# Attention with a pair of heads per attend matmul, and sums and normalising for two groups at once

## What was changed

An attend is 4 matmuls a group instead of 8: the weights are the 74 columns of a pair of heads, the moving side the values of both heads for both images (68 columns). The result has 74 rows (head of the pair, token), and in each row also the products with the other head's values. `sums` takes two groups at once and multiplies the reciprocals with `image_of`, which zeroes those of the other head; `normalised` takes two groups at once. `turn_back` is a matmul with `head_rows` (two stacked identities), which adds the two row halves, in place of a transpose. The copy of the turned probabilities of group 2 goes from VectorE to ScalarE, the second half of `proj_c` from ScalarE to GpSimd; a constant is made on GpSimd; some PSUM banks and the order of a few steps differ.

```diff
--- before.py
+++ after.py
@@ -135,8 +135,9 @@
         shifted = sb("shifted", [TT, QN, QW])
         probs = sb("probs", [TT, QN, PAIRS, 2, T])
         probsT = sb("probsT", [128, QN, PAIRS, TT])
-        ysum_r = sb("ysum_r", [T, QN, 2 * PAIRS, 2])
-        y = sb("y", [T, TILES, 2, D])
+        ysum_r = sb("ysum_r", [TT, QN, 2 * PAIRS * 2])
+        y = sb("y", [TT, DT, TILES, 2, 2 * PAIRS, DH])
+        head_rows = sb("head_rows", [TT, T])
         yT = sb("yT", [128, DT, N])
         h2 = sb("h2", [128, DT, N])
         xc2 = sb("xc2", [128, DT, N])
@@ -171,8 +172,8 @@
         ps = ctx.enter_context(nc.psum_tensor("ps", [128, 8, 512], F32))
 
         WARM, VEC_MEAN, EMB, VAR = 4, 2, (0, 1), 5
-        K_PS, Q_PS, S_PS, V_PS, ALPHA_P = (6, 2), (7, 3), slice(4, 8), (0, 1), 2
-        PT_PS, Y_PS, YT_PS, H2_MEAN = (3, 0, 3, 4), (1, 6, 7, 5), (1, 0, 6, 7), 4
+        K_PS, Q_PS, S_PS, V_PS, ALPHA_P = (6, 2), (7, 3), slice(4, 8), (1, 0), 2
+        PT_PS, Y_PS, YT_PS, H2_MEAN = (3, 1, 3, 4), (0, 1, 6, 7), (1, 0, 6, 7), 4
         XC2, VAR2, LOGITS, COMBT = (2, 3), 5, 5, 4
         U_RING, ACC, W_RING = (1, 0, 6, 7), (2, 3), (5, 4, 6, 7)
 
@@ -201,7 +202,7 @@
         q_even_done, q_odd_done, key_b0_done, key_b1_done = sems("q_even_done q_odd_done key_b0_done key_b1_done")
         vx_done = [sem(f"vx_done{n}") for n in range(TILES)]
         s_ps, max_done, shift_done, exp_done = sems("s_ps max_done shift_done exp_done")
-        pT_ps, pT_done, pT2_done, y_ps, ysum_done, y_done = sems("pT_ps pT_done pT2_done y_ps ysum_done y_done")
+        pT_ps, pT_done, y_ps, ysum_done, y_done, head_rows_done = sems("pT_ps pT_done y_ps ysum_done y_done head_rows_done")
         yT_ps, yT0_done, yT1_done = sems("yT_ps yT0_done yT1_done")
 
         wp_abs_done, wp_abs_sum_done, alpha_p_ps = sems("wp_abs_done wp_abs_sum_done alpha_p_ps")
@@ -305,6 +306,7 @@
                                      base=0, pattern=[[-T, 2]], channel_multiplier=1))
             const(pool.affine_select(out=image_of[:], in_=image_of[:], compare_op=ALU.is_ge, fill=0.0,
                                      base=T - 1, pattern=[[T, 2]], channel_multiplier=-1))
+            pool.tensor_tensor(head_rows[:], ident[0:TT, 0:T], ident[0:TT, T:TT], ALU.add).then_inc(head_rows_done, 1)
             pool.wait_ge(rows_cleared, 1)
             for i in range(2):
                 const(pool.tensor_copy(vx[0:TT, :, :, i, DH].rearrange("p n h -> p (n h)"),
@@ -373,8 +375,10 @@
                 pool.wait_ge(ld_x[i], 16)
             mean_steps(pool.tensor_tensor(mean_products[:], xT[:], minus_mean[:, :, None].to_broadcast([128, KT, NPATCH]),
                                           ALU.mult), 1)
-            pool.wait_ge(proj_over0_done, 1)
-            pool.tensor_scalar(proj_c[:, 0], proj_over[:, 0], -float(D), minus_proj[:, 0:1], ALU.mult, ALU.add).then_inc(proj_c0_done, 1)
+            for kt in range(DT):
+                pool.wait_ge((proj_over0_done, proj_over1_done)[kt], 1)
+                pool.tensor_scalar(proj_c[:, kt], proj_over[:, kt], -float(D), minus_proj[:, kt:kt + 1],
+                                   ALU.mult, ALU.add).then_inc((proj_c0_done, proj_c1_done)[kt], 1)
             mean_steps(pool.tensor_tensor(mean_products[:, 0:HALF], mean_products[:, 0:HALF], mean_products[:, HALF:KT],
                                           ALU.add), 2)
             for k in range(HALF):
@@ -500,8 +504,9 @@
             turned(0)
             turned(1)
             exponentials(2)
+            magnitude_mean(1)
             exponentials(3)
-            magnitude_mean(1)
+            turned(2)
             turned(3)
             magnitude_mean(0)
 
@@ -512,8 +517,6 @@
                 act.activation(yT[:, kt, 0:TT], ps[:, YT_PS[TILES * kt], 0:TT], ACT.Identity,
                                scale=alpha_v[:, kt:kt + 1], bias=vec[:, BV, kt:kt + 1]).then_inc((yT0_done, yT1_done)[kt], 1)
 
-            act.wait_ge(proj_over1_done, 1)
-            act.activation(proj_c[:, 1], proj_over[:, 1], ACT.Identity, scale=-float(D), bias=minus_proj[:, 1:2]).then_inc(proj_c1_done, 1)
             for kt in range(DT):
                 output(kt)
 
@@ -651,30 +654,29 @@
                                          accum_out=minus_proj[:, kt:kt + 1]).then_inc((proj_over0_done, proj_over1_done)[kt], 1)
 
 
-            def sums(q):
-                dve.wait_ge(y_ps, q + 1)
-                Y = ps[0:T, Y_PS[q], 0:2 * PAIRS * 2 * VC].rearrange("p (h i v) -> p h i v", i=2, v=VC)
-                dve.reciprocal(ysum_r[:, q], Y[:, :, :, DH]).then_inc(ysum_done, 1)
-
-            def normalised(q):
-                mt, n = divmod(q, TILES)
-                dve.wait_ge(ysum_done, q + 1)
-                Y = ps[0:T, Y_PS[q], 0:2 * PAIRS * 2 * VC].rearrange("p (h i v) -> p h i v", i=2, v=VC)
-                dve.tensor_tensor(y[:, n].rearrange("p i (m h d) -> p m h i d", m=DT, d=DH)[:, mt], Y[:, :, :, 0:DH],
-                                  ysum_r[:, q, :, :, None].to_broadcast([T, 2 * PAIRS, 2, DH]), ALU.mult).then_inc(y_done, 1)
-
+            def attended(mt):
+                first, last = Y_PS[TILES * mt], Y_PS[TILES * mt + 1]
+                return ps[0:TT, first:last + 1:last - first, 0:2 * PAIRS * 2 * VC].rearrange("p n (g v) -> p n g v", v=VC)
+
+            def sums(mt):
+                dve.wait_ge(y_ps, TILES * (mt + 1))
+                dve.reciprocal(ysum_r[:, TILES * mt:TILES * (mt + 1)], attended(mt)[:, :, :, DH]).then_inc(ysum_done, 1)
+                dve.wait_ge(ysum_done, 2 * mt + 1)
+                own = ysum_r[:, TILES * mt:TILES * (mt + 1)].rearrange("p n (i r a) -> p (n i r) a", i=2, a=2)
+                dve.tensor_tensor(own, own, image_of[:, None, :].to_broadcast([TT, TILES * 2 * PAIRS, 2]),
+                                  ALU.mult).then_inc(ysum_done, 1)
+
+            def normalised(mt):
+                dve.wait_ge(ysum_done, 2 * (mt + 1))
+                dve.tensor_tensor(y[:, mt].rearrange("p n i h d -> p n (i h) d"), attended(mt)[:, :, :, 0:DH],
+                                  ysum_r[:, TILES * mt:TILES * (mt + 1), :, None].to_broadcast([TT, TILES, 4 * PAIRS, DH]),
+                                  ALU.mult).then_inc(y_done, 1)
+
+            projection(0)
             projection(1)
-            dve.wait_ge(pT_ps, 3)
-            dve.tensor_copy(probsT[0:TT, 2].rearrange("p r t -> p (r t)"), ps[0:TT, PT_PS[2], 0:PAIRS * TT]).then_inc(pT2_done, 1)
-            projection(0)
-            sums(0)
-            sums(1)
-            normalised(0)
-            normalised(1)
-            sums(2)
-            normalised(2)
-            sums(3)
-            normalised(3)
+            for mt in range(DT):
+                sums(mt)
+                normalised(mt)
 
             def output(kt):
                 dve.wait_ge((alpha_v0_done, alpha_v1_done)[kt], 1)
@@ -915,20 +917,20 @@
 
 
                 mt, n = divmod(q, TILES)
-                pe.wait_ge(*((pT_done, q + 1), (pT_done, q + 1), (pT2_done, 1), (pT_done, q))[q])
-                for hd in range(2 * PAIRS):
-                    r, a = divmod(hd, 2)
-                    mm = pe.matmul(ps[0:T, Y_PS[q], hd * 2 * VC:(hd + 1) * 2 * VC], probsT[:, q, r, a * T:(a + 1) * T],
-                                   vx[:, n, mt * 2 * PAIRS + hd].rearrange("p i v -> p (i v)"), start=True, stop=True)
+                pe.wait_ge(pT_done, q + 1)
+                for r in range(PAIRS):
+                    hd = mt * 2 * PAIRS + 2 * r
+                    Y = ps[0:TT, Y_PS[q], 0:4 * PAIRS * VC].rearrange("p (i h v) -> p i h v", i=2, v=VC)
+                    mm = pe.matmul(Y[:, :, 2 * r:2 * r + 2], probsT[:, q, r],
+                                   vx[:, n, hd:hd + 2].rearrange("p a i v -> p i a v"), start=True, stop=True)
                 mm.then_inc(y_ps, 1)
 
             def turn_back(q):
 
                 mt, n = divmod(q, TILES)
-                pe.wait_ge(y_done, q + 1)
+                pe.wait_ge(y_done, mt + 1)
                 for i in range(2):
-                    mm = pe.transpose(ps[:, YT_PS[q], i * T:(i + 1) * T], y[:, n, i, mt * 128:(mt + 1) * 128],
-                                      ident[0:T, 0:T])
+                    mm = pe.matmul(ps[:, YT_PS[q], i * T:(i + 1) * T], y[:, mt, n, i].rearrange("p h d -> p (h d)"), head_rows[:], start=True, stop=True)
                 mm.then_inc(yT_ps, 1)
 
 
@@ -959,17 +961,18 @@
             attend(0)
             pe.wait_ge(pT_done, 1)
             turn(2)
+            attend(1)
             pe.wait_ge(shift_done, QN)
-            attend(1)
             turn(3)
             attend(2)
             attend(3)
+            pe.wait_ge(head_rows_done, 1)
             turn_back(0)
             turn_back(1)
-            turn_back(2)
             pe.wait_ge(proj_over0_done, 1)
             pe.wait_ge(proj_over1_done, 1)
             fill(ALPHA_P, 3)
+            turn_back(2)
             turn_back(3)
             pe.wait_ge(proj_c0_done, 1)
```

## The computation

```python
h = tok(x, W, b); h = concat([cls_tok, h], axis=1)            # 32 images, 37 tokens, D = 256
h = h + attn(layernorm(h), ...)                               # 16 heads of 16
h = h + ffn(layernorm(h), ...)                                # 16 routed experts, top 4, and 4 shared units

def attn(x, Wq, bq, Wk, bk, Wv, bv, Wp, bp):                  # weights binarised: mean(|W|) * sign(W)
    q = split_heads(binlinear(x, Wq, bq))
    k = split_heads(binlinear(x, Wk, bk))
    v = split_heads(binlinear(x, Wv, bv))
    att = softmax(einsum('bhtd,bhsd->bhts', q, k) * scale, axis=-1)
    y = einsum('bhts,bhsd->bhtd', att, v)
    return binlinear(y.transpose(0, 2, 1, 3).reshape(B, T, C), Wp, bp)
```

## The kernel as it stood

| | before |
|---|---|
| time, median of 3 | 53.42 us (52.78 to 53.54) |
| the profiled execution's own time | 53.24 us |
| its span, slowest core | 51.5 us (cores 50.3 to 51.5) |
| granted TensorE clock, every core | 1.000 |
| PE busy | 45.5 us (88%), 429 matmul passes |
| PEld (weight loads) busy | 38.4 us (74%) |
| DVE / ACT / POOL busy | 29.8 / 21.2 / 23.8 us |
| share of PE in the chain that ended last | 68% |

### Its profile

One profiled execution on the slowest core, in us unless ns is written; L12 is line 12 of the kernel. 1 busy time (PEld: TensorE's weight loads), 2 busy tenths in 40 slices (PEclk: granted clock), 3 DMA queues, 4 the chain that ended last, 5 costly groups with the idle time before them and its releaser, 6 DMA issues.

```text
span 51.5 us, 1243 instructions; the slowest of 8 cores (50.3 to 51.5 us)
## 1 busy us (share of the span) xinstructions
PE 45.5 (88%) x429; PEld 38.4 (74%) x429; DVE 29.8 (58%) x106; ACT 21.2 (41%) x54; POOL 23.8 (46%) x69
## 2 busy tenths in 40 slices
PE   3999998919959999999799999999999999999800
PEld 1333938719946678897599999999898979999600
DVE  0875078013899979997404689999905929300310
ACT  3607077097198896574234499333303300000000
POOL 1867719200199999498775558987000000000000
PEclk9999999999999999999999999999999999999999
DMA  0489799989930183799999999999310000000030
GB/s 0 95 267 119 262 281 159 179 226 310 373 126 0 35 273 124 175 289 289 277 264 324 283 312 315 337 289 366 143 32 0 0 0 0 0 0 0 0 97 21
DMA packets 4038, 8.56 MB, mean 166 GB/s; under 512 B 576, under 2 KB 1728, under 8 KB 4032
## 3 DMA queue, kind: packets, MB, share of 16 engines
q1 hardware_dynamic: 4000, 8.48, 56.4%
q0 software_dynamic: 32, 0.01, 0.3%
HBM read 8.33 MB, written 0.15 MB: 165 GB/s over the span
## 4 chain that ended last, share of the span: by engine, by line
PE 68%; DMA 13%; SPq 5%; issue 3%; DVE 3%; ACT 1%; DVEq 0%; ACTq 0%
PE ps L987 21%; PE ps L1039 20%; DMA wT<-in_attn_wT 13%; PE ps L921 5%; PE ps L881 4%; PE ps L895 3%; PE ps L910 3%; SPq L236 3%; PE ps L858 2%; SPq L232 2%; PE ps L942 2%; PE ps L875 2%; PE ps L930 2%; PE ps L1006 1%; PE ps L1029 1%
## 5 line engine op out<-in xcount | busy, mean ns | idle before, releaser
L1039 PE MATMUL ps<-g,down 128*128 128x148 f32 x80 | 10.9, 292 | 0.0
L1039 PEld LDWEIGHTS ps<-g,down 128*128 128x128 f32 x80 | 10.3, 190 | 0.2
L987 PE MATMUL ps<-xn,up 128*128 128x148 f32 x64 | 9.1, 292 | 0.0
L987 PEld LDWEIGHTS ps<-xn,up 128*128 128x128 f32 x64 | 8.3, 190 | 0.1
L821 PE MATMUL ps<-const-float32-0.0 128*128 128x512 bf16 x16 | 5.6, 518 | 0.9 <-PEq L1110 0.9
L545 ACT ACTIVATE th<-ps 128x296 f32<-128x296 f32 x8 | 3.2, 413 | 6.2 <-PE ps L987 4.2
L712 DVE TENSOR_TENSOR g<-g,ps 128x296 f32<-128x296 f32 x8 | 3.2, 458 | 2.8 <-PE ps L1029 2.8
L821 PEld LDWEIGHTS ps<-const-float32-0.0 128*128 128x128 bf16 x16 | 1.9, 131 | 3.7 <-issue 3.3
L846 PEld LDWEIGHTS ps<-xT,tokw_c 128*128 128x128 f32 x24 | 3.2, 189 | 0.9 <-DMA xT<-in_patches 0.7
L846 PE MATMUL ps<-xT,tokw_c 128*128 128x144 f32 x24 | 3.4, 293 | 0.2 <-DMA xT<-in_patches 0.2
L706 DVE SCALAR_TENSOR_TENSOR g<-th,ps 128x296 f32<-128x296 f32 x8 | 3.6, 452 | 0.0
(11 more groups left out here) (141 smaller groups left out, 86.1 us busy)
## 6 DMA issues: line engine op xcount, KB each, us to landing
up<-in_up_w SPq DMA_DIRECT2D x5, 512.0 KB, 9.8
down<-in_down_w SPq DMA_DIRECT2D x5, 512.0 KB, 13.5
wT<-in_attn_wT SPq DMA_DIRECT2D x4, 256.0 KB, 8.0
tokw<-in_tok_w SPq DMA_DIRECT2D x3, 256.0 KB, 5.0
wn<-in_attn_w SPq DMA_DIRECT2D x3, 256.0 KB, 8.5
xT<-in_patches SPq DMA_DIRECT2D x3, 144.0 KB, 5.2
out_hT<-res SPq DMA_DIRECT2D x2, 74.0 KB, 1.8
vec<-in_vectors POOLq DMA_DIRECT2D x1, 6.0 KB, 3.9
```

Of the source, the lines that this page charges most:

```text
L987: mm = pe.matmul(ps[:, U_RING[j % 4], i * N:(i + 1) * N], up[:, PAIR * j + i, kt], tokens[:, kt], start=(kt == 0), stop=(kt == DT - 1))
L1039: mm = pe.matmul(ps[:, ACC[dt], 0:N], down[:, PAIR * j + i, dt * 128:(dt + 1) * 128], g[:, j, i], start=(j == 0 and i == 0), stop=(j == NP ...
```

## Timing with the edit

The kernel now needs 3.3% more time.

| | before | after |
|---|---|---|
| time, median of 4 | 53.48 us (52.78 to 54.06) | 55.11 us (54.62 to 55.46) |
| the profiled execution's own time | 53.24 us | 55.23 us |
| span, slowest core | 51.5 us | 53.5 us (cores 51.4 to 53.5) |
| PE busy, passes | 45.5 us, 429 | 46.0 us, 405 |
| from first attend to last addition, cores at full clock | 29.47 to 29.51 us | 30.62 to 30.64 us |

The kernel became slower by 3.3%, ratio 1.033 (1.027 to 1.039).

A forecast was written before the change was run, and what follows sets the result against it. TensorE was taken to set the pace from the first attend to the end. 53.42 - 0.3 (gain) + 1.0 (loss) = 54.1 us, taken as 54.0 for possibly cheaper passes; range 53.1 to 54.8.

The forecast's parts named there:

- its sum: Whole kernel: 53.42 - 0.3 + 1.0 = 54.1 us, taken as 54.0 as some passes may be cheaper.
- time lost up to the projection's end reaches the end of the kernel as it is: From first attend to end: TensorE sets the pace and hardly idles, so lost time reaches the end nearly whole.
- An attend of 8 wide passes at 75 ns wins 0.28 us in all: Attends: 0.60 instead of 0.69 us, 0.09 saved each; the fourth ends at about 22.45 instead of 22.73 us.
- VectorE needs 1.3 us behind the last attend: Last two groups' reciprocal, mask product and large product: 1.3 us with waits; last y at about 23.75 instead of 23.51.
- Both last turn_backs follow, 115 ns a pass, 0.92 us: Behind the last y: two turn_backs instead of one, four passes each, 0.46 us a group, ending at 24.7 us.
- The bound given, 125 ns a pass: turn_back passes: full f32 matmuls with 128 weight columns cost at most the variance pass's 125 ns, say 115.
- The loss up to the projection's end is 0.7 us: Projections: 1.1 us after the turn_backs, ending at 25.8 instead of 25.06 us, 0.7 us later.
- another 0.1 in case passes were cheaper: Final sum: 54.1 us lowered to 54.0, as some passes may be cheaper.
- its unlikely case: turn_backs and first half's sums hold back TensorE, router's chain slips another 0.4 us: 54.7 us; slower by over 2%, 0.19.

## Looking back

### Why the prediction was wrong

It put the time at 54.0 us with 54.8 as the upper bound; 55.11 us was measured, against 53.48 before. The direction of its sum was right, and its size less than half. The step that failed is that time lost up to the projection's end reaches the end of the kernel as it is: behind the projection another 0.23 us was lost in the router, and falls of TensorE's clock, which the prediction put at nothing, added 0.4 to 0.5 us (an estimate, worked out below).

The main cause of the slowdown, on every core: in the changed kernel VectorE's sums and normalising for the last two groups, and behind them both last turn_backs, stand in series between the last attend and the projection. The projection ended 0.92 us later after the first attend than before (6.66 against 5.74 us). By terms: the attends and the turns between them won 0.33 us; between the last attend and the last turn_backs, 0.97 us of TensorE's own work (three turn_backs and the fills, matmuls without a use that keep it busy) became 1.39 us of waiting for VectorE, a loss of 0.41; the turn_backs behind that grew from 0.24 to 1.08 us, a loss of 0.84. With the turn_backs made as transposes of half the rows (the odd heads' products left out), in 0.44 us for both, 0.65 us of that came back, and the stretch from the first attend to the last addition, 30.63 us with the change and 29.48 before, fell by 0.55 us. With the moves of work between engines alone, made in the kernel before, the stretch did not change at all (29.48 us).

Step by step:

- An attend of 8 wide passes at 75 ns wins 0.28 us in all. Measured 79 ns a pass in the run of sixteen; the four attends won 0.27 us, and the turns between them another 0.05. Right.
- VectorE needs 1.3 us behind the last attend. Measured 1.33 us in the chain, 0.37 + 0.20 + 0.70 and gaps. Right.
- Both last turn_backs follow, 115 ns a pass, 0.92 us. The passes started 114 ns apart, 0.91 us for the eight, so the price of a pass was right. The chain shows 1.08 us, as TensorE starts anew behind a wait and the last pass outlasts that distance by 0.17 us. This the prediction left out, and the term was short by 0.16 us. The bound given, 125 ns a pass or 1.00 us for the eight, was passed for this reason.
- The loss up to the projection's end is 0.7 us. Measured 0.92. The forecast then took off another 0.1 in case passes were cheaper; they were not.
- Time lost at the projection reaches the end nearly one to one. Here it failed, twice. First, the router: the delay moved VectorE's router steps onto GpSimd's cast and product, the group sums took 0.78 instead of 0.35 us and the masking 0.87 instead of 0.36. VectorE's chain became longer than TensorE's work beside it, and the end slipped by 0.23 us more. With GpSimd's constant made earlier both steps were short again and 0.15 us of it came back. The prediction had named the router's chain, but only for its unlikely case.
- Second, the clock, which the prediction did not speak of, as every core had been at full clock. 7 of 32 core executions of the changed kernel show a fall to 1.2 GHz, against 3 of 192 of the kernel before. The one profiled fell at the projections, for some 3.4 us; where the other six fell is not known. A core that fell had a span 1.1 us longer (53.17 against 52.05 in the mean). As the slowest of eight cores sets the time, one core in five is enough to be felt: in two of the four executions the slowest core was a fallen one.

The sum of the measured parts is 0.92 + 0.23 = 1.15 us on every core at full clock. The medians differ by 1.63 us. An estimate from the spans of the four executions says what the falls were worth: with 1.1 us taken off every fallen core, the slowest cores would have been at 53.5, 52.9, 53.0 and 52.6 us instead of 53.5, 52.9, 53.3 and 53.7, and the median time 54.66 instead of 55.11. By that 0.4 to 0.5 us belong to the falls, and without them the time would have lain within the range. It rests on four executions, and the scatter of the first loads over the cores is as large: in the profiled execution the slowest core was one at full clock whose first attend began at 20.49 us, where the other seven began at 19.03 in the mean.

That more waiting before the last two turn_backs makes more cores fall was tested. Without the three fill matmuls that keep TensorE busy in the wait, it waited 0.54 us there; with all else the same, 42 of 48 core executions fell and the kernel took 56.88 us. All eight cores of the profiled execution fell between the last turn_backs and a point just behind the projections. The Trainium skill, "TensorE: Matmul & The Clock Gate", section "HAM oscillation — how this bites in real kernels", tells of a kernel whose bursts of matmuls are parted by waits for DMA of several microseconds, and which returns to half rate in each of them. The falls here have the same form, bursts and waits, but came with a wait of only 0.54 us, far shorter than those. Waiting alone is not the whole of it, though. With the fills in place, as in the changed kernel, TensorE stood still for only 0.12 us there and 7 of 32 fell; with turn_backs of half the passes it waited 0.58 us behind the fills, and 1 of 32 fell. What part the narrow passes have stays open.

An explanation that looked strong fell. Normalising two groups at once seems to cost, since the first of the two must wait for the second. With one group at a time the kernel took 57.91 us: VectorE's four rounds of reciprocal, mask product (which zeroes the reciprocals of the other head) and normalising then fill it from the first y to the last, the projection ended a microsecond later still, and 28 of 40 core executions show the lower clock. Of the 1.5 us by which the last y came later, 1.1 us is what the four mask products took beyond 0.17 us each. The kernel before did single groups without a mask product; that single groups would be cheap without it here was not run.

The slow VectorE steps have one thing in common. A mask product over 74x16 elements took 0.17 us free and 0.88 us while a GpSimd addition of two SBUF tensors ran, which took 1.09 us, and ended 0.03 us behind it. The group sums and the masking, slowed beside GpSimd's cast and product, also read both inputs from SBUF. The normalising products, which read PSUM, took their 0.42 us at any time. The Trainium skill, "SBUF — State Buffer", section "SBUF: two separate sides", says that VectorE and GpSimd share one pair of SBUF ports as an exclusive lock, which a VectorE operation with two SBUF inputs needs when GpSimd reads SBUF; these rows agree. Not every overlap cost as much: before the change the masking ran in 0.36 us over the last 0.25 us of GpSimd's cast. The scaling of the router's weights, with one large SBUF input, was slowed too when it fell on a GpSimd addition, 0.95 against 0.39 us.

### What to carry to other kernels

Fewer, wider matmuls move work to what must undo the widening: here 0.33 us won on TensorE was paid with a mask product and larger products on VectorE, and with turn_backs that went from one pass to two a block, all of it behind the last attend. Price what stands behind the last result of a stage, not the stage's sum; add what the last pass outlasts the distance between passes by where TensorE starts anew behind a wait (0.17 us here); and where a second engine's chain runs only 0.1 us inside TensorE's, as the router's did, take no delay as reaching the end one to one. Where a change makes TensorE wait for another engine in the middle of a busy stretch, even for half a microsecond, add the risk of a fall of the clock, about 1.1 us a core here, and keep the fill matmuls that bridge the wait.

### What the hardware showed that was not expected

- F32 passes with 128 weight columns and 37 moving ones started 114 ns apart, and those with 128 and 148 took 125 to 130 ns each (0.50 us for four, 6.25 for 48). Passes with 74 weight columns took 75 ns with 16 moving columns and 79 ns with 68, those with 37 and 34 took 43 ns (0.69 us for sixteen). In these shapes the weight columns set the pace more than the moving ones.
- A product over 74x16 elements, 0.17 us of work, took up to 0.88 us beside a GpSimd addition of 1.09 us.
- A wait of 0.54 us in a stretch that is otherwise full went with a fall to 1.2 GHz in 42 of 48 core executions; with three fill matmuls in the wait it was 7 of 32. A wait of 0.58 us behind the fills, with half the passes around it, went with 1 of 32.
